# Reordering the score, value and transpose work of two images in the attention layers of a fused transformer

### Which function is being tuned?

```python
qkv = ...                                   # (B, 144, 576): q, k, v, 12 heads of 16
scores = einsum('bhqd,bhkd->bhqk', q, k) * scale
attn = softmax(scores, axis=-1)             # causal in layer 0, full in layer 1
y = einsum('bhqk,bhkd->bhqd', attn, v)
h = h + y.reshape(B, T, C) @ w_proj.T + b_proj
```

### What does the change do?

Scores of image 1's first two groups now come before its values and right behind image 0's; the values of image 0 lie between the scores of both, and those of image 1 come after all scores. The transposes of image 0's group 1 and of image 1's groups 0 and 1 come after image 1's values. ScalarE does all exponentials before its copies. VectorE does the copy of image 1's values after all maxima, and the copy of image 1's first transposes after the normalisation of image 0's tail. The values of the two images swap PSUM banks, one wait of the tail transposes moves to later consumers, and image 1's tail queries are built later in layer 0.

```diff
-VALUE_BANKS = [4, 6]
+VALUE_BANKS = [6, 4]
...
# ScalarE
                 exp_a(l, 0, 2)
                 exp_b(l, 0)
-                transposed(l, 0, 1)
                 exp_a(l, 1, 2)
                 exp_b(l, 1)
+                transposed(l, 0, 1)
                 transposed(l, 1, 1)
                 transposed(l, 1, 2)
...
# VectorE
             dve.wait_ge(qt_copied, 1)
-            for b in range(G):
-                queries_b(b)
+            queries_b(0)
...
                 maxima_a(l, 0, 0)
+                maxima_a(l, 0, 1)
                 values_out(l, 0)
-                maxima_a(l, 0, 1)
-                values_out(l, 1)
+                maxima_a(l, 1, 0)
+                maxima_a(l, 1, 1)
                 if l == 1:
                     dve.wait_ge(q_ready, 2)
                     dve.wait_ge(q1_ready, 1)
-                    for b in range(G):
-                        queries_b(b)
-                maxima_a(l, 1, 0)
-                maxima_a(l, 1, 1)
+                    queries_b(0)
+                queries_b(1)
                 transposed_a(l, 0, 0)
                 maxima_a(l, 0, 2)
                 maxima_b(l, 0)
-                transposed_a(l, 1, 0)
                 maxima_a(l, 1, 2)
                 maxima_b(l, 1)
+                values_out(l, 1)
                 normalise_tail(l, 0)
+                transposed_a(l, 1, 0)
                 transposed_a(l, 0, 2)
                 transposed_b(l, 0)
                 factors(l, 0)
...
# TensorE: in transposes_b the wait on pt_act is gone; transposes_x has it, and values for image 0
...
                 scores_a(l, 0, 0)
-                values_in(l, 0, slice(l, 2))
+                if l == 0:
+                    pe.wait_ge(yrep_ready, 1)
+                    values_in(l, 0, slice(0, 1))
                 pe.wait_ge(k_ready, 2 * l + 1)
                 scores_a(l, 0, 1)
-                values_in(l, 1)
-                pe.wait_ge(v_ready, G * l + 1)
+                values_in(l, 0, slice(1, 2))
                 if l == 1:
                     pe.wait_ge(kbd_ready, 3)
                 scores_a(l, 1, 0)
-                pe.wait_ge(v_ready, G * l + 2)
+                pe.wait_ge(v_ready, G * l + 1)
                 scores_a(l, 1, 1)
                 transposes_a(l, 0, 0)
                 scores_a(l, 0, 2)
                 scores_b(l, 0)
-                transposes_a(l, 0, 1)
-                transposes_a(l, 1, 0)
                 scores_a(l, 1, 2)
                 scores_b(l, 1)
+                values_in(l, 1)
+                transposes_a(l, 0, 1)
+                pe.wait_ge(v_ready, G * l + 2)
+                transposes_a(l, 1, 0)
+                transposes_a(l, 0, 2)
                 transposes_a(l, 1, 1)
-                transposes_a(l, 0, 2)
                 keep_clock(3, bank(0, VALUES))
                 transposes_b(l, 0)
```

More of the change, by code:

```diff
@@ L1168, in transposes_b @@
                 pe.wait_ge(pb_ready[b], l + 1)
-                pe.wait_ge(pt_act[b], l + 1 if b == 0 else 2 * l + 1)
                 dst = ps[:, bank(b, TAIL_T), :]
@@ L1186, in transposes_x @@
                 pe.wait_ge(inv_ready[b], l + 1)
+                pe.wait_ge(pt_act[b], l + 1 if b == 0 else 2 * l + 1)
                 dst = ps[:, bank(b, SPREAD_T), :]
@@ L1195, in values @@
                 pe.wait_ge(pt_dve[b] if b == 0 else pt_act[b], 2 * l + 2)
+                if b == 0:
+                    pe.wait_ge(pt_act[0], l + 1)
                 pe.wait_ge(ptb_ready[b], l + 1)
```

### Where does the old version spend its time?

The page is one execution under the profiler, slowest core; times in us unless marked ns, Lnnn a source line. Parts: engine busy times, 40 slices in busy tenths (PEclk is TensorE's granted clock), DMA queues, the critical chain, the costliest instruction groups (busy, mean ns, idle before and its releaser), DMA issues.

```text
span 202.2 us, 3782 instructions; the slowest of 8 cores (200.4 to 202.2 us)
## 1 busy us (share of the span) xinstructions
PE 188.3 (93%) x1416; PEld 149.4 (74%) x1416; DVE 142.8 (71%) x369; ACT 73.5 (36%) x242; POOL 44.6 (22%) x95
## 2 busy tenths in 40 slices
PE   7785999999999999899999998999999999999992
PEld 2362666866757675577669898866899999999991
DVE  0856577796556658874549999726868996998573
ACT  2110316961004266920121011021626745673330
POOL 4000039999700699900000000000000000000000
PEclk9999999999999999999999999999999999999999
DMA  6899999263500087170000000000000268000001
GB/s 148 208 315 250 288 259 237 56 168 110 108 0 0 2 213 174 43 191 26 0 3 0 0 3 0 0 0 3 0 2 5 74 144 211 2 0 0 3 0 44
DMA packets 7591, 16.64 MB, mean 82 GB/s; under 512 B 1524, under 2 KB 2740, under 8 KB 7574
## 3 DMA queue, kind: packets, MB, share of 16 engines
q1 hardware_dynamic: 7158, 16.22, 31.5%
q10 hardware_dynamic: 416, 0.20, 0.3%
HBM read 16.19 MB, written 0.22 MB: 81 GB/s over the span
## 4 chain that ended last, share of the span: by engine, by line
PE 61%; DVE 24%; DMA 7%; ACT 3%; SPq 2%; issue 2%; DVEq 0%
DMA work<-in_wtok 7%; PE ps L983 6%; DVE work L293 4%; PE ps L1387 3%; DVE work L311 3%; PE ps L1391 3%; PE ps L1390 3%; PE ps L1389 3%; PE ps L1388 3%; PE ps L1141 3%; PE ps L1125 2%; PE ps L1204 2%; PE ps L1037 2%; PE ps L1284 2%; PE ps L1107 2%; PE ps L1402 2%
## 5 line engine op out<-in xcount | busy, mean ns | idle before, releaser
L983 PE MATMUL ps<-filler 128*128 128x512 bf16 x102 | 28.4, 398 | 1.8 <-POOL ones_d L359 1.3
L450 ACT ACTIVATE work<-ps,nmax 128x128 f32<-128x128 f32 (+1 forms) x48 | 18.4, 531 | 8.6 <-DVE nmax L743 8.6
L543 ACT ACTIVATE work<-ps 128x288 f32<-128x288 f32 x27 | 11.0, 412 | 24.4 <-PE ps L1391 24.3
L983 PEld LDWEIGHTS ps<-filler 128*128 128x128 bf16 x102 | 9.9, 104 | 11.7 <-issue 2.9
L1387 PE MATMUL ps<-y_hi,wa_hi 128*128 128x288 f32 x54 | 16.6, 307 | 0.3 <-DVE work L926 0.3
L924 DVE TENSOR_TENSOR work<-work,ps 128x288 f32<-128x288 f32 x24 | 10.9, 452 | 8.1 <-ACT work L543 7.1
L1391 PE MATMUL ps<-y_lo,wb 128*128 128x288 f32 x54 | 15.9, 295 | 0.0
L1390 PE MATMUL ps<-y_hi,wb 128*128 128x288 f32 x54 | 15.9, 295 | 0.0
L1388 PE MATMUL ps<-y_lo,wa_hi 128*128 128x288 f32 x54 | 15.9, 294 | 0.0
L1389 PE MATMUL ps<-y_hi,wa_lo 128*128 128x288 f32 x54 | 15.9, 294 | 0.0
L382 POOL TENSOR_TENSOR wb<-raw_b,wb 64x192 fp32r<-64x192 f32 x20 | 11.3, 596 | 13.3 <-DVE adrep L815 13.0
(11 more groups left out here) (269 smaller groups left out, 447.4 us busy)
## 6 DMA issues: line engine op xcount, KB each, us to landing
raw_a<-in_wgu_a SPq DMA_DIRECT2D x9, 384.0 KB, 3.8
raw_b<-in_wgu_b SPq DMA_DIRECT2D x9, 384.0 KB, 5.3
work<-in_wtok SPq DMA_DIRECT2D x5, 576.0 KB, 10.6
raw_d<-in_wdn SPq DMA_DIRECT2D x9, 288.0 KB, 6.2
w_qkv<-in_w_qkv SPq DMA_DIRECT2D x3, 432.0 KB, 13.5
work<-in_tok_x SPq DMA_DIRECT2D x1, 480.0 KB, 3.8
w_out<-in_w_out SPq DMA_DIRECT2D x2, 144.0 KB, 12.0
lora_b<-in_lora_b SPq DMA_DIRECT2D x1, 288.0 KB
```

Of the source, the lines that this page charges most:

```text
L450: ins = fn(pa[:, b, hh // HC, 0:KEYS[l], hh % HC], src, ACT.Exp, bias=nmax[:, b, hh:hh + 1], accum_out=total[:, b, hh:hh + 1])
L983: mm(ps[:, bk, :], full(filler), filler[:, :].unsqueeze(1).to_broadcast([128, 4, 128]), start=True, stop=True)
```

### How long did it take before?

| what | before |
|---|---|
| time, median of 3 runs (lowest to highest) | 206.11 us (205.69 to 207.0) |
| the profiled execution, its time | 204.07 us |
| its span (slowest core; cores 200.4 to 202.2) | 202.2 us |
| busy: TensorE / VectorE / ScalarE / GpSimd | 188.3 / 142.8 / 73.5 / 44.6 us |
| attention of layer 0, stretch 28.60 to 53.40 us: TensorE / VectorE / ScalarE / GpSimd busy | 23.98 / 18.54 / 12.66 / 23.86 us |
| attention of layer 1, stretch 70.00 to 94.70 us: the same | 23.20 / 17.61 / 12.87 / 15.07 us |
| granted TensorE clock in both stretches | 1.00 |

### What happened to the run time?

Slower: a run takes 2.2% more time than it did.

| | before | after |
|---|---|---|
| time, median (lowest to highest), 4 runs each | 206.29 us (205.69 to 207.0) | 210.3 us (210.03 to 210.89) |
| ratio after / before, 95% interval | | 1.0215 (1.0173 to 1.0258) |
| the profiled execution, its time | 204.07 us | 210.18 us |
| its span (slowest core; all cores) | 202.2 us (200.4 to 202.2) | 208.4 us (206.0 to 208.4) |
| granted TensorE clock, mean, lowest to highest core | 0.992 to 1.000 | 0.975 to 0.992 |

The change made the kernel slower: the medians differ by 4.0 us, or 1.9%, and the ratio says 2.2%, with an interval clear of 1. The ratios leave out slow runs, of which the kernel before had three among its fourteen executions beside the experiments (209.5 to 217.8 us; the median of all fourteen is 205.96 us, that of the other eleven 205.78).

What follows compares the result with a forecast made beforehand. The chain through VectorE, not ScalarE or TensorE alone, was taken to bound the changed stretch. 206.1 us plus 2.2 (first layer) and 1.4 (second) gave 209.7 us, range 207.4 to 212.2.

Steps and rivals of the forecast that it cites:

- The round trip: Between image 0's tail normalisation and tail copy: 3.1 us where 0.68 were in the first layer, about 2.8 us in the second.
- The new score order: Both attention layers: exponentials about 1.4 and 2.9 us earlier, normalisation of image 0's tail only about 0.2 and 0.7 us earlier.
- everything behind image 0's tail copy shifts by the whole of this: After the tail copy: all later work moves with it, +2.2 us in the first layer, +1.4 us in the second.
- The clock: TensorE, high side: about 2 us idle in each layer might lower its granted clock, 1.00 before; no time given.
- the sum: Whole kernel: 206.1 us plus 2.2 us for the first layer and 1.4 us for the second, or 209.7 us.
- One reading: First layer, before the change: TensorE has long done all other transposes by image 0's tail, with a 0.81 us filler behind.

### Why was the prediction right in its time and where its steps missed?

The forecast was 209.7 us and slower; measured were 210.3 us against 206.29. The main cause of the loss is the one it named: VectorE copies image 1's first transposes only after it has normalised image 0's tail, TensorE needs that copy before it can write image 1's second group into the same bank, and that group stands ahead of image 0's tail transposes in TensorE's queue. With those transposes moved behind the tail transposes, and all else of the change kept, the kernel took 205.89 us beside 205.96 us of the kernel before. With that one copy moved in the kernel before, and nothing else, it took 214.06 us.

- The round trip is VectorE's copy, TensorE's transposes of image 1's second group, the fillers and the tail transposes, where one copy of 0.68 us stood before. It was put at 3.1 us in layer 0 and about 2.8 us in layer 1. On every core whose clock held it measured 3.16 us in layer 0 (43.34 to 46.50 us on one core of the changed kernel) and 2.95 us in layer 1 (85.84 to 88.79 us on one core with TensorE's idle time filled). This step held.
- The new score order was to bring the exponentials forward by 1.4 and 2.9 us, and the normalisation by only 0.2 and 0.7 us, since VectorE copies image 1's late values ahead of it. Counted from the first score matmul, as medians of eight cores, the exponentials ended 1.5 and 2.5 us earlier, and the normalisation began 0.05 us earlier in layer 0 (11.91 for 11.96) and 0.5 us in layer 1 (12.37 for 12.90). On the slowest core VectorE stood 0.90 and 1.50 us waiting for the late values. So the step held in kind, with a smaller gain. What was not forecast is that in layer 1 the normalisation itself ran shorter (1.63 us on the slowest core, 86.33 to 87.96, where it was 2.32 us, 83.30 to 85.62), and its end came 1.1 us earlier in the median; why it did was not tried. Over both layers the gain at that end is 1.1 us where 0.9 was forecast, but split otherwise.
- That everything behind image 0's tail copy shifts by the whole of this was a little too much. Where the clock held, the two layers grew by about 1.9 and 1.2 us (medians of the eight cores with the idle time filled), 3.1 us in all in place of the forecast 3.6. In layer 0 the part behind the tail copy became shorter, 9.02 us (46.50 to 55.52) where it was 9.60 (43.84 to 53.44).
- The clock is the term that the sum left out; it stood only as a possibility on the high side. In the profiled execution it fell on five of the eight cores in layer 0 and on six in layer 1, and took about 1.5 us more in each layer there (27.78 against 26.33 us in layer 0, 26.89 against 25.39 in layer 1). With TensorE's idle time filled by fillers the kernel took 208.55 us. The median core's span was 201.7 us before, 204.6 us with the idle time filled and 206.9 us with the change: the order alone takes 2.9 us of it, and the lower clock 2.3 us. The kernel's times, which go by the slowest core, don't separate the two, as the intervals of the ratios overlap (1.0061 to 1.0209 filled, 1.0173 to 1.0258 with the change).
- So it was partly luck that the time came out so close: the order cost less than forecast, and the clock, not in the sum, made it up.
- One reading was loose and bore on nothing: TensorE had not done all other transposes ahead of image 0's tail, as those of image 1's third group came behind it, at 43.65 us.

On the clock, the Trainium skill (TensorE: Matmul & The Clock Gate, "Wait — 56ns, not 53.3ns?") gives start-to-start times of 426.7 ns cold (at 1.2 GHz) and 215.7 ns warm (at 2.4 GHz) for 512 columns; by the fillers here the trace agrees, 427 ns where the clock fell (44.93 to 46.21 us for three) and 217 ns where it held (44.78 to 45.43).

### What carries over to other kernels?

When work is moved later on one engine's queue, look up which semaphore its old place fed, and what stands behind the waiter in the other engine's fixed queue: here a copy of 0.7 us, itself needed by nothing urgent, held up a tail transpose that was. Price the trip out and back by the rows, with the fillers in between, and look for the item in the waiter's queue that can go behind the urgent one; moving four transposes took the whole loss away. And count the idle time that a new wait gives TensorE, since what comes right behind it is on the chain and may run at half the clock, as on most cores here.

### What did the runs show of the hardware that was not expected?

Idle times of 1.77 to 1.82 us, alike on all eight cores in layer 0, went with a fall of the granted clock on five of them (0, 1, 2, 6 and 7) and with none on the three others. In layer 1 the idle times were 1.16 to 1.45 us; the clock fell on six cores, the one with 1.16 us among them, and held on two (6 and 7), one of which had the longest. An idle time of 3.70 us in the kernel with one copy moved was followed by fillers at 1.48 us in place of 0.81. With TensorE's idle time filled, and also with the second group's transposes moved behind the tail transposes, one core each lost its clock at another place, in layer 1 ahead of the copy, where no idle time of TensorE in the 4 us before was above 0.67 us; the layer took 1.3 to 1.6 us longer there than on the other cores. What decides for a core was not tried.
